# Fourier stage of a two-layer model: mixing and norm products as four groups of 32 output columns, the transform of 512 tokens as four column groups

## The chip, the core and the metric

The kernel runs on one core of a Trainium2 chip. Its engines work side by side and meet at semaphores: TensorE (PE, and PEld for its weight loads), VectorE (DVE), ScalarE (ACT), GpSimd (POOL) and SyncE (SP, which here only issues DMAs). The metric is the device time of one execution in microseconds (us).

## The reference

The whole model is two blocks over x of shape 16 x 16 x 16 x 256 (image, row, column, channel): a Fourier mixing and an expert stage, then an attention stage and another expert stage. The change lies in the first stage alone, which computes

```python
x = x + _L0_conv_ref(_ln_c(x), t, weights1, ke_weights, ke_bias)
# _ln_c: (v - mean) / sqrt(var + 1e-6) over the 256 channels
...
    w_temb = wt[..., 0] + 1j * wt[..., 1]              # per row t, column i, mode (16 modes)
    w = weights1[..., 0] + 1j * weights1[..., 1]       # per column i, output column o, mode
    x_ft = jnp.fft.rfft(x, axis=-1)[..., :MODES]
    out = x_ft * w_temb[None]
    out = jnp.einsum('btix,iox->btox', out, w)
    norm = jnp.einsum('tix,iox->tox', jnp.abs(w_temb), jnp.abs(w)) + 1e-12
    norm = jax.nn.relu(norm / C_CONST - 1.0) + 1.0
    out = out / norm[None]
    ...
    return jnp.fft.irfft(out_ft, n=L, axis=-1)
```

## The kernel before

The 4096 tokens lie as 32 tiles of 128 tokens (one tile is half an image: 8 rows of 16 columns). The Fourier stage is written out engine by engine in one block; each engine follows its own list in program order and waits at semaphores, so the order in the code is the order on the chip.

The steps, with the lines of the code before:

- SP loads x twice, in four chunks each: turned (`mix_xT`, channels on partitions, L1966) and as rows (`x_res`, L1968), alternately. Once the third chunk of rows is there it issues the loads of the first expert weights (`gate_raw`, L1973, and `up_raw`).
- `transform(o)` (PE, L2186), for eight blocks of 512 tokens: the forward transform. The stationary side is the table `dft` (128 channels x 32 values: 16 cosines, 16 sines), the moving side 512 tokens of `mix_xT`, over two halves of the channels. Blocks 0 and 1 need turned chunk 0, blocks 2 and 3 chunk 1, and so on.
- `copy_columns(o)` (ACT, L1992) copies the result to `mix_columns`, and `turn_columns(o)` (PE, L2194) turns it, so that tokens lie on partitions again (`mix_spec` in PSUM). PE's order is transform 0, transform 1, the small theta product, then for each block o: turn o, transform o+2. There are two banks for the results and two `mix_columns` buffers.
- ACT builds the block diagonal weights `mix_bd` 2 (magnitudes), 0 (real) and 1 (imaginary) from the small weights, eight activations each (L1983), between the copies; the square roots for the layer norm (`root`, L1996) stand between them too.
- DVE takes the layer norm's statistics (`gather_stats(0..3)`, L2044, one for each chunk of rows), the deviations (L2062 to L2066) after each `root`, then `normalise(half)` (L2071 to L2075, which waits until four, then eight blocks are turned) and `spectrum` (L2087 to L2091, the product with theta: once for half 0, then for half 1 in two groups of 8 modes).
- Norm products (PE, L2212): for each of 16 modes a 128 x 128 stationary block of `mix_bd` 2 against 2 moving columns.
- Mixing products (PE, L2220 and L2221): for each of 16 modes two products into the same 64 columns of `mix_mix`, with `mix_bd` 0 and 1 as 128 x 128 stationary blocks and 64 moving columns of the spectrum. They go in two groups of 8 modes; PE waits for the spectrum's groups, and DVE for the semaphore `mixed`.
- DVE, meanwhile: the norm's reciprocal, four `gate_low` pieces of the expert weights (L187; they need ACT's `gate_high`, L218), the scaling of mixing group 0 (L2162), four more `gate_low` pieces, the scaling of group 1.
- Then PE turns the scaled result (L2225), ACT and DVE split it in a high and a low part (`mix_turned`, L2028 and L187), PE does the inverse transform (L182 to L184, 96 products) and DVE adds it to `x_res` (L2174, 16 additions). With the last addition the stage ends, and the router of the first expert stage begins.

All products of this stage but the inverse transform are in f32. The trace shows each f32 matmul as two records on PE and two on PEld (a transpose is one); the counts below are records.

Of the kernel before, what the change touches and what calls it, by code (L numbers as in the profile page):

```python
# [15 lines left out]
ACT = mybir.ActivationFunctionType  # L16
# [7 lines left out]
P = 128  # L24
IMAGES, ROWS, COLS, C = 16, 16, 16, 256
TOKENS = IMAGES * ROWS * COLS
TILES = TOKENS // P
KC = C // P
HALVES = TILES // IMAGES
ROWS_T = ROWS // HALVES  # L30
MODES = 16
# [14 lines left out]
RING = 2  # L46
# [60 lines left out]
def build(nc, A, out):  # L107
    _, where = constants()
    ctx = ExitStack()
    with ctx:  # L110
# [12 lines left out]
        def sb(name, shape, dt=F32, on=ctx, side=None):  # L123
            return on.enter_context(nc.sbuf_tensor(name, shape, dt, side=side))
# [10 lines left out]
        def K(name, parts=P):  # L135
            kind, at, w = where[name]
            return konst[kind][0:parts, at:at + w]
# [1766 lines left out]
        with ExitStack() as on:  # L1904
# [5 lines left out]
            s = {n: sem(f"mix_{n}") for n in ("var", "sqrt", "rows", "columns", "dft", "chain",  # L1910
                                              "arg", "sin", "emb", "theta", "magnitude2", "magnitude", "block_diag",
                                              "spectrum", "mixed", "norm", "scaled", "turned", "turned_high", "turned_low", "row", "added")}
            with ExitStack() as held:
                xT = sb("mix_xT", [P, KC * TOKENS], on=held)
                bd = {r: sb(f"mix_bd{r}", [P, MODES * P], on=held) for r in (2, 0, 1)}
                place_tables("konst_mix", held)
                spectral = sb("mix_spectral", [P, COLS * MODES * 2 + 4 * MODES + ROWS], on=held)
                w_abs = sb("mix_wabs", [P, COLS * MODES], on=held)
                w_sq = sb("mix_wsq", [P, COLS * MODES], on=held)
                arg = sb("mix_arg", [2 * MODES, ROWS], on=held)  # L1920
                turns = sb("mix_turns", [2 * MODES, ROWS], on=held)
                emb = sb("mix_emb", [2 * MODES, ROWS], on=held)
                emb_x = sb("mix_embx", [2 * MODES, ROWS * COLS], on=held)
                theta = sb("mix_theta", [P, HALVES * 2 * MODES], on=held)
                theta_sq = sb("mix_theta_sq", [P, HALVES * MODES], on=held)
                theta_abs = sb("mix_theta_abs", [P, HALVES * MODES], on=held)
                columns = [sb(f"mix_columns{b}", [2 * MODES, 512], on=held) for b in range(RING)]
                spec = sb("mix_spec_sb", [P, MODES * 3 * TILES], on=held)
                raw = sb("mix_raw", [P, TILES * 2 * MODES], on=held)
                tmp = [sb(f"mix_tmp{b}", [P, HALF_T * MODES], on=held) for b in range(4)]  # L1930
                rnorm = sb("mix_rnorm", [P, HALVES * MODES], on=held)
                scaled = sb("mix_scaled", [P, TILES * 2 * MODES], on=held)
                stats_h = sb("mix_stats", [P, HALF_T * 6], on=held)
                twice_h, var_h, sqrt_h, rstd_h, newton_h, dc_h = (sb(f"mix_{n}", [P, HALF_T], on=held)
                                                                  for n in ("twice", "var_eps", "sqrt_v", "rstd", "newton", "dc"))
                turned = [sb(f"mix_turned{n}", [P, 8 * P], HALF, on=held) for n in range(2)]
                idft = [sb(f"mix_idft{n}", [P, C], HALF, on=held) for n in range(2)]
# [7 lines left out]
            bankT = [pb(f"mix_bankT{b}", 512, on=on) for b in range(RING)]  # L1945
            spec_ps = pb("mix_spec", TILES * 2 * MODES, on=on)
            mix_ps = pb("mix_mix", MODES * 2 * TILES, on=on)
            small_ps = pb("mix_small", 512, on=on)
# [28 lines left out]
            def _(act):  # L1977
# [10 lines left out]
                def copy_columns(o):  # L1988
                    act.wait_ge(s["rows"], o + 1)
                    if o >= RING:  # L1990
                        act.wait_ge(s["dft"], o - RING + 1)
                    nc.scalar.activation(columns[o % RING][:, :], bankT[o % RING][0:2 * MODES, :], ACT.Copy).then_inc(s["columns"], 1)  # L1992

                def root(half):
                    act.wait_ge(s["var"], half + 1)
# [181 lines left out]
            def _(pe):  # L2177
                dft = K("dft").rearrange("p (k f) -> p k f", k=KC)

                def transform(o):  # L2180
                    if o % 2 == 0:
                        pe.wait_ge(loads[f"xt{o // 2}"], 16)
                    if o >= RING:
                        pe.wait_ge(s["columns"], o - RING + 1)
                    for kc in range(KC):
                        last = nc.tensor.matmul(bankT[o % RING][0:2 * MODES, :], dft[:, kc, :], xT[:, kc * TOKENS + o * 512:kc * TOKENS + (o + 1) * 512],  # L2186
                                                start=(kc == 0), stop=(kc == KC - 1))
                    last.then_inc(s["rows"], 1)

                def turn_columns(o):  # L2190
                    pe.wait_ge(s["columns"], o + 1)
                    for t in range(4):
                        j = o * 4 + t
                        last = nc.tensor.transpose(spec_ps[:, j * 32:(j + 1) * 32], columns[o % RING][:, t * P:(t + 1) * P], K("ident", 2 * MODES)[:, 0:2 * MODES])  # L2194
                    last.then_inc(s["dft"], 1)
                pe.wait_ge(loads["konst_mix"], 16)
                transform(0)
                transform(1)
# [1 line left out]
                for h in range(HALVES):  # L2200
                    last = nc.tensor.matmul(small_ps[:, h * 32:(h + 1) * 32], emb_x[:, h * P:(h + 1) * P], ke, start=True, stop=True)
# [7 lines left out]
                ta = theta_abs[:, :].rearrange("p (h m) -> p m h", h=HALVES)  # L2209
                pe.wait_ge(s["magnitude"], 2)  # L2210
                for m in range(MODES):
                    last = nc.tensor.matmul(small_ps[:, 128 + m * HALVES:128 + (m + 1) * HALVES], bd[2][:, m * P:(m + 1) * P],  # L2212
                                            ta[:, m, :], start=True, stop=True)
                last.then_inc(s["norm"], 1)
                pe.wait_ge(s["block_diag"], 3)
                for g in range(2):
                    pe.wait_ge(s["spectrum"], 2 + g)
                    for m in range(g * GROUP_M, (g + 1) * GROUP_M):
                        dst = mix_ps[:, m * 64:(m + 1) * 64]
                        nc.tensor.matmul(dst, bd[0][:, m * P:(m + 1) * P], spec[:, m * 96 + 32:m * 96 + 96], start=True, stop=False)  # L2220
                        last = nc.tensor.matmul(dst, bd[1][:, m * P:(m + 1) * P], spec[:, m * 96:m * 96 + 64], start=False, stop=True)  # L2221
                    last.then_inc(s["mixed"], 1)
                pe.wait_ge(s["scaled"], 2 * HALVES)
                for g in range(8):
                    last = nc.tensor.transpose(bankT[g // 4][:, g % 4 * P:(g % 4 + 1) * P], scaled[:, g * P:(g + 1) * P],  # L2225
                                               K("ident"))
# [153 lines left out]
```

## Time and profile before

| | us |
|---|---|
| median of three runs | 1118.08 (1117.77 to 1118.6) |
| the profiled execution, whole time | 1117.34 |
| its span in the trace | 1115.3 |
| PE busy | 960.4 (86%) |
| DVE busy | 617.2 (55%) |
| ACT busy | 521.8 (47%) |
| Fourier stage, to the end of its last addition | 65.8 |

The times in the rows are from the start of the span. A timeline row merges like instructions that follow one another: start, length from the first start to the last end, engine, line, operation, names, count, and in brackets the idle time ahead and what ended it. The busy shares are means over stages with very different limits: what this change is worth is read from the first 66 us, and from what follows a shift of their end.

### The profile page before, as it was taken

How to read it: one execution, taken by the hardware profiler on the slowest of the kernel's cores; microseconds unless marked ns; L12 is line 12 of the kernel's file. 1: busy time of each engine (PE TensorE's matmuls, PEld its weight loads, DVE VectorE, ACT ScalarE, POOL GpSimd, SP SyncE). 2: the span in 40 equal slices, each digit the busy share in tenths (PEclk: the TensorE clock that was granted, in tenths of full speed). 3: DMA queues.
4: the chain of work that ended last, by engine and by line, in shares of the span. 5: the costliest groups of instructions: out<-in, count | busy, mean ns of one | idle time of the engine just before them, and what ended most of it. 6: DMA issues, size and time to landing. Idle time of an engine off the chain costs nothing. (4 is left out here: it accounts for less than half of the span.)

```text
span 1115.3 us, 19881 instructions
## 1 busy us (share of the span) xinstructions
PE 960.4 (86%) x5702; PEld 797.9 (72%) x5702; DVE 617.2 (55%) x1714; ACT 521.8 (47%) x1336; POOL 268.2 (24%) x274
## 2 busy tenths in 40 slices
PE   6866579999999999995568898998755799998999
PEld 2743368888888888885345666676544699997998
DVE  6887643232332323322856677766888355555776
ACT  6527354343443434443234433433335466667774
POOL 0000022121221212102773200000000445443775
PEclk9558659999999999998689999999555799999999
DMA  9544401111111111113743111112230344443655
GB/s 384 246 152 151 151 29 48 58 52 53 53 52 58 49 56 53 52 42 111 230 141 95 57 39 39 38 39 76 86 141 1 123 136 140 138 133 116 191 155 150
DMA packets 63236, 114.72 MB, mean 103 GB/s; under 512 B 9698, under 2 KB 43124, under 8 KB 62132
## 3 DMA queue, kind: packets, MB, share of 16 engines
q1 hardware_dynamic: 49908, 77.74, 19.8%
q0 software_dynamic: 12960, 35.41, 11.0%
q8 instruction: 55, 0.90, 0.3%
q10 hardware_dynamic: 288, 0.47, 0.1%
q14 instruction: 25, 0.20, 0.1%
HBM read 73.98 MB, written 39.59 MB: 102 GB/s over the span
## 5 line engine op out<-in xcount | busy, mean ns | idle before, releaser
L601 POOL DMA_INDIRECT experts_rows_sb<-h_rows,choices x142 | 134.3, 946 | 711.5 <-POOLq L429 382.9
L796 DVE TENSOR_TENSOR experts_a_sb<-experts_a_sb,experts_bankU 128x512 f32<-128x512 f32 x71 | 48.9, 689 | 225.3 <-PE experts_bankU L184 225.3
L747 ACT ACTIVATE experts_a_sb<-experts_bankG 128x512 f32<-128x512 f32 (+1 forms) x142 | 69.6, 490 | 92.5 <-PE experts_bankG L184 92.4
L738 ACT ACTIVATE experts_hT<-experts_bankH 128x256 fp32r<-128x256 f32 x142 | 54.2, 382 | 90.5 <-PE experts_bankH L664 90.4
L760 ACT ACTIVATE experts_y_sb<-experts_bankY 128x256 f32<-128x256 f32 x142 | 54.6, 384 | 86.9 <-PE experts_bankY L181 66.8
L1185 POOL DMA_INDIRECT attn_y<-y_rows,choices x64 | 64.9, 1015 | 90.4 <-POOLq L121 38.2
L182 PE MATMUL attn_bankC<-attn_padded,attn_w_high 128*128 128x512 f32 x144 | 68.1, 473 | 18.1 <-ACT attn_feat L1471 15.9
L917 POOL DMA_INDIRECT shared_y<-y_rows,choices x64 | 68.8, 1074 | 38.4 <-POOLq L556 19.2
L181 PE MATMUL experts_bankY<-down_plain,experts_aT_plain 128*128 x284 | 72.9, 379 | 0.0
L187 DVE TENSOR_TENSOR experts_aT<-experts_bankA,experts_aT 128x256 fp32r<-128x256 f32 x142 | 59.6, 420 | 22.9 <-ACT experts_aT L755 22.9
L671 PE MATMUL experts_bankA<-konst_sb,experts_a_sb 128*128 128x128 f32 x426 | 69.9, 273 | 1.7 <-DVE experts_aT L187 1.7
L187 DVE TENSOR_TENSOR experts_hT<-experts_bankH,experts_hT 128x256 fp32r<-128x256 f32 x142 | 59.8, 421 | 18.7 <-ACT experts_hT L738 18.7
L664 PE MATMUL experts_bankH<-konst_sb,experts_rows_sb 128*128 128x128 f32 x284 | 55.6, 278 | 16.4 <-issue 14.2
L182 PE MATMUL experts_bankG<-gate_high,experts_hT 128*128 x142 | 69.5, 490 | 0.0
L184 PE MATMUL attn_bankC<-attn_padded,attn_w_low 128*128 128x512 f32 x144 | 62.7, 436 | 0.0
L183 PE MATMUL attn_bankC<-attn_padded,attn_w_high 128*128 128x512 f32 x144 | 62.7, 435 | 0.0
L796 DVE TENSOR_TENSOR experts_a_sb<-experts_a_sb,experts_bankG 128x256 f32<-128x256 f32 x71 | 29.9, 421 | 57.9 <-ACT experts_a_sb L747 57.9
L664 PEld LDWEIGHTS experts_bankH<-konst_sb,experts_rows_sb 128*128 128x128 f32 x284 | 37.4, 143 | 26.8 <-issue 17.5
L184 PE MATMUL experts_bankG<-gate_high,experts_hT 128*128 x142 | 56.6, 398 | 0.0
L183 PE MATMUL experts_bankG<-gate_low,experts_hT 128*128 x142 | 56.3, 396 | 0.0
L184 PE MATMUL experts_bankU<-up_high,experts_hT 128*128 x142 | 55.7, 393 | 0.0
L182 PE MATMUL experts_bankU<-up_high,experts_hT 128*128 x142 | 55.7, 392 | 0.0
(368 smaller groups left out, 2723.3 us busy)
## 6 DMA issues: line engine op xcount, KB each, us to landing
y_rows<-experts_y_sb SPq DMA_DIRECT2D x142, 128.0 KB, 1.7
h_rows<-xn SPq DMA_DIRECT2D x32, 256.0 KB, 2.1
mix_xT<-in_xt SPq DMA_DIRECT2D x4, 1024.0 KB, 12.2
x_res<-in_x SPq DMA_DIRECT2D x4, 1024.0 KB, 14.1
gate_raw<-in_L_ffn_gate_w SPq DMA_DIRECT2D x2, 2048.0 KB, 12.9
up_raw<-in_L_ffn_up_w SPq DMA_DIRECT2D x1, 4096.0 KB, 24.7
x_rows<-x_res SPq DMA_DIRECT2D x16, 256.0 KB, 2.5
x_res<-x_rows SPq DMA_DIRECT2D x8, 512.0 KB, 4.6
```

Source lines behind the costliest of these rows:

```text
L181: return nc.tensor.matmul(out, left[0], right[0], start=start, stop=stop)
L182: nc.tensor.matmul(out, left[0], right[0], start=start, stop=False)
L183: nc.tensor.matmul(out, left[0], right[1], start=False, stop=False)
L184: return nc.tensor.matmul(out, left[1], right[0], start=False, stop=stop)
L187: return eng.tensor_tensor(low, whole, high.bitcast(F32), ALU.subtract)
L601: nc.gpsimd.indirect_dma_start(rows[t % DEPTH][:, :], None, h_dram, bass.IndirectOffsetOnAxis(ap=ids_i[:, t:t + 1], axis=0)).then_inc(s_ro ...
L664: last = nc.tensor.transpose(bankH[:, kc * P:(kc + 1) * P], rows[i % DEPTH][:, kc * P:(kc + 1) * P], K("ident"))
L671: last = nc.tensor.transpose(bankA[:, k * P:(k + 1) * P], a_sb[i % RING][:, k * P:(k + 1) * P], K("ident"))
L747: nc.scalar.activation(a_sb[i % RING][:, :], bankG[i % RING][:, 0:hidden], ACT.Silu if gate is not None else ACT.Relu).then_inc(s["act"], 1)
L796: nc.vector.tensor_tensor(a_sb[i % RING][:, :], a_sb[i % RING][:, :], bankU[i % RING][:, 0:hidden], ALU.mult).then_inc(s["a"], 1)
L917: nc.gpsimd.indirect_dma_start(routed[u % DEPTH][:, :], None, y_dram, bass.IndirectOffsetOnAxis(ap=pos_i[:, t + k * TILES:t + k * TILES + ...
L1185: nc.gpsimd.indirect_dma_start(y_in[u % Y_RING][:, :], None, y_dram, bass.IndirectOffsetOnAxis(ap=pos_i[:, j + k * TILES:j + k * TILES + 1 ...
```

## The change

Three groups of matmuls are cut into narrower ones that write different 32-partition strips of PSUM, which is to say that they occupy different groups of 32 columns of the TensorE array:

- A transform of 512 tokens (32 output partitions, 512 moving columns) becomes four of 128 tokens, whose results stand one above the other on partitions 0 to 31, 32 to 63, and so on. So `mix_columns` is 128 x 128 and no longer 32 x 512, ACT's copy is of that shape, and one 128 x 128 transpose takes the place of four.
- Each norm product (128 stationary columns) becomes four of 32 stationary columns.
- Each mixing product (128 stationary columns, 64 moving) becomes four of 32 stationary columns, with the same 64 moving columns. The order is real, four strips, then imaginary, four strips.

The waits, the other engines' lists and all DMAs are as before.

```diff
@@ -1924,7 +1924,7 @@
-                columns = [sb(f"mix_columns{b}", [2 * MODES, 512], on=held) for b in range(RING)]
+                columns = [sb(f"mix_columns{b}", [P, P], on=held) for b in range(RING)]
@@ -1989,7 +1989,7 @@
-                    nc.scalar.activation(columns[o % RING][:, :], bankT[o % RING][0:2 * MODES, :], ACT.Copy).then_inc(s["columns"], 1)
+                    nc.scalar.activation(columns[o % RING][:, :], bankT[o % RING][:, 0:P], ACT.Copy).then_inc(s["columns"], 1)
@@ -2183,16 +2183,15 @@
                     for kc in range(KC):
-                        last = nc.tensor.matmul(bankT[o % RING][0:2 * MODES, :], dft[:, kc, :], xT[:, kc * TOKENS + o * 512:kc * TOKENS + (o + 1) * 512],
-                                                start=(kc == 0), stop=(kc == KC - 1))
+                        for t in range(4):
+                            at = kc * TOKENS + o * 512 + t * P
+                            last = nc.tensor.matmul(bankT[o % RING][t * 2 * MODES:(t + 1) * 2 * MODES, 0:P], dft[:, kc, :], xT[:, at:at + P],
+                                                    start=(kc == 0), stop=(kc == KC - 1))
                     last.then_inc(s["rows"], 1)
 
                 def turn_columns(o):
                     pe.wait_ge(s["columns"], o + 1)
-                    for t in range(4):
-                        j = o * 4 + t
-                        last = nc.tensor.transpose(spec_ps[:, j * 32:(j + 1) * 32], columns[o % RING][:, t * P:(t + 1) * P], K("ident", 2 * MODES)[:, 0:2 * MODES])
-                    last.then_inc(s["dft"], 1)
+                    nc.tensor.transpose(spec_ps[:, o * P:(o + 1) * P], columns[o % RING][:, :], K("ident")).then_inc(s["dft"], 1)
@@ -2209,16 +2208,18 @@
                 for m in range(MODES):
-                    last = nc.tensor.matmul(small_ps[:, 128 + m * HALVES:128 + (m + 1) * HALVES], bd[2][:, m * P:(m + 1) * P],
-                                            ta[:, m, :], start=True, stop=True)
+                    for t in range(0, P, 32):
+                        last = nc.tensor.matmul(small_ps[t:t + 32, 128 + m * HALVES:128 + (m + 1) * HALVES], bd[2][:, m * P + t:m * P + t + 32],
+                                                ta[:, m, :], start=True, stop=True)
                 last.then_inc(s["norm"], 1)
...
                     for m in range(g * GROUP_M, (g + 1) * GROUP_M):
-                        dst = mix_ps[:, m * 64:(m + 1) * 64]
-                        nc.tensor.matmul(dst, bd[0][:, m * P:(m + 1) * P], spec[:, m * 96 + 32:m * 96 + 96], start=True, stop=False)
-                        last = nc.tensor.matmul(dst, bd[1][:, m * P:(m + 1) * P], spec[:, m * 96:m * 96 + 64], start=False, stop=True)
+                        for r, at in ((0, m * 96 + 32), (1, m * 96)):
+                            for t in range(0, P, 32):
+                                last = nc.tensor.matmul(mix_ps[t:t + 32, m * 64:(m + 1) * 64], bd[r][:, m * P + t:m * P + t + 32], spec[:, at:at + 64],
+                                                        start=(r == 0), stop=(r == 1))
                     last.then_inc(s["mixed"], 1)
```

On TensorE, from the start of the stage, the list stood as follows before (partitions x columns of the result, then how many in a row; the first and the last of the repeating part are shown):

```order
L2186 MATMUL mix_bankT<-mix_xT,konst_mix_sb 32x512 x4
L2201 MATMUL mix_small<-mix_spectral,mix_embx 128x32 x2
L2194 MATMUL mix_spec<-konst_sb,mix_columns 128x32 x4
L2186 MATMUL mix_bankT<-mix_xT,konst_mix_sb 32x512 x2
...
L2194 MATMUL mix_spec<-konst_sb,mix_columns 128x32 x8
L2212 MATMUL mix_small<-mix_theta_abs,mix_bd 128x2 x16
L2220 MATMUL mix_mix<-mix_spec_sb,mix_bd 128x64
L2221 MATMUL mix_mix<-mix_spec_sb,mix_bd 128x64
```

and now:

```order
L2188 MATMUL mix_bankT<-mix_xT,konst_mix_sb 32x128 x16
L2200 MATMUL mix_small<-mix_spectral,mix_embx 128x32 x2
L2194 MATMUL mix_spec<-konst_sb,mix_columns 128x128
L2188 MATMUL mix_bankT<-mix_xT,konst_mix_sb 32x128 x8
...
L2194 MATMUL mix_spec<-konst_sb,mix_columns 128x128 x2
L2212 MATMUL mix_small<-mix_theta_abs,mix_bd 32x2 x64
L2221 MATMUL mix_mix<-mix_spec_sb,mix_bd 32x64 x128
```

No step has changed its place among the others. The transforms went from 16 matmuls to 64, the turns from 32 to 8, the norm products from 16 to 64 and the mixing products from 32 to 128.

## Rows read from the trace of the kernel before

**Rows 1.** Timeline, DVE, 0 to 75 us: start, length, engine, line, operation

```profile
15.35 2.71 DVE L2044 BATCH_NORM_STATS2 mix_stats<-x_res 128x6 f32<-128x256 f32 x8
...
20.28 0.25 DVE L2062 RECIPROCAL mix_rstd<-mix_sqrt_v 128x16 f32<-128x16 f32 x1 [0.56 <-ACT mix_sqrt_v L1996]
...
22.45 0.17 DVE L2071 SCALAR_TENSOR_TENSOR mix_dc<-means,mix_spec 128x16 f32<-128x16 f32 x1 [1.08 <-PE mix_spec L2194]
...
26.30 5.30 DVE L2044 BATCH_NORM_STATS2 mix_stats<-x_res 128x6 f32<-128x256 f32 x16
...
39.05 4.63 DVE L187 TENSOR_TENSOR gate_low<-gate_raw,gate_high 128x1024 fp32r<-128x1024 f32 x4
44.03 0.76 DVE L2162 TENSOR_TENSOR mix_scaled<-mix_mix,mix_rnorm 128x256 f32<-128x256 f32 x2 [0.34 <-PE mix_mix L2221]
...
50.86 0.76 DVE L2162 TENSOR_TENSOR mix_scaled<-mix_mix,mix_rnorm 128x256 f32<-128x256 f32 x2 [1.53 <-PE mix_mix L2221]
```

**Rows 2.** Timeline, PE, 0 to 60 us

```profile
7.91 5.70 PE L2186 MATMUL mix_bankT<-mix_xT,konst_mix_sb 128*32 128x512 f32 x8 [7.91 <-DMA mix_xT<-in_xt]
...
26.66 1.90 PE L2186 MATMUL mix_bankT<-mix_xT,konst_mix_sb 128*32 128x512 f32 x4
...
29.60 4.24 PE L2212 MATMUL mix_small<-mix_theta_abs,mix_bd 128*128 128x2 f32 x32
36.94 0.66 PE L2220 MATMUL mix_mix<-mix_spec_sb,mix_bd 128*128 128x64 f32 x2 [3.09 <-DVE mix_spec_sb L2091]
...
51.67 1.97 PE L2225 MATMUL mix_bankT<-konst_sb,mix_scaled 128*128 128x128 f32 x8 [0.85 <-DVE mix_scaled L2162]
```

**Rows 3.** Timelines, PE and PEld, around existing column-grouped products and one turn

```profile
703.41 0.65 PE L1361 MATMUL attn_bankX<-moe_xT,router_sb 128*32 128x128 f32 x16
...
703.41 0.38 PEld L1361 LDWEIGHTS attn_bankX<-moe_xT,router_sb 128*32 128x32 f32 x16 [0.43 <-issue]
...
799.57 1.08 PE L1361 MATMUL attn_bankX<-moe_xT,router_sb 128*32 128x128 f32 x16
...
574.26 1.08 PE L1234 MATMUL attn_bankQ<-attn_feat,qk_w 128*32 128x256 f32 x8
...
29.24 0.32 PEld L2194 LDWEIGHTS mix_spec<-konst_sb,mix_columns 32*128 32x128 f32 x4 [0.43 <-ACT mix_columns L1992]
```

**Rows 4.** Timeline, ACT, 0 to 75 us

```profile
14.14 5.04 ACT L1983 ACTIVATE mix_bd<-mix_wabs,konst_mix_sb 128x256 f32<-128x256 f32 x8
19.09 1.04 ACT L1992 ACTIVATE mix_columns<-mix_bankT 32x512 f32<-32x512 f32 x2
20.05 0.20 ACT L1996 ACTIVATE mix_sqrt_v<-mix_var_eps 128x16 f32<-128x16 f32 x1
...
35.22 7.67 ACT L218 ACTIVATE gate_high<-gate_raw 128x1024 fp32r<-128x1024 f32 x8
```

**Rows 5.** L1489: ns min/median/max of a copy of 128 x 128 from PSUM

```profile
L1489 ACT ACTIVATE moe_logits_t<-attn_bankX x8: 258/277/312, 706.1 to 834.1; 128x128 f32<-128x128 f32 x8
```

**Rows 6.** Tiles `mix_xT`, `x_res`, `gate_raw`: load issues (ns, first and last start), landing

```profile
L1966 SPq DMA_DIRECT2D mix_xT<-in_xt x4: 551/558/670, 1.2 to 5.1; - x4
...
DMA to landing us min/median/max: 6.6/12.2/17.9
...
L1968 SPq DMA_DIRECT2D x_res<-in_x x4: 582/600/662, 1.9 to 5.7; - x4
...
DMA to landing us min/median/max: 8.4/14.1/19.8
...
L1973 SPq DMA_DIRECT2D gate_raw<-in_L_ffn_gate_w x2: 328/380/433, 20.4 to 20.8; - x2
...
DMA to landing us min/median/max: 10.3/12.9/15.5
```

**Rows 7.** Busy time by stretch: PE, PEld, DVE, ACT, POOL, granted clock, DMA

```profile
34.00:66.00 32.00, 26.76 (x168) 25.91 (x168) 26.82 (x50) 10.09 (x13) 0.00 (x0) 0.50 0.31 132
...
84.00:124.00 40.00, 29.70 (x132) 13.83 (x130) 27.69 (x74) 25.61 (x49) 0.00 (x0) 0.79 0.43 158
```

## The prediction

> **What bounds the kernel now.** I read the waits and timelines of the first 66 us, engine by engine, since nothing behind the Fourier stage is edited. The stage ends with DVE's additions, so the question is which waits of DVE end late because of TensorE. DVE's timeline has four that matter [rows 1]: 0.56 us for ACT's square root at 20.28, 1.08 us for the turned transform at 22.45, 0.34 us for mixing group 0 at 44.03, 1.53 us for mixing group 1 at 50.86. Together 3.51 us. Between them DVE works without a pause, and mixing itself starts at 36.94 because DVE's spectrum was late, not because TensorE was [rows 2]. So the 13.9 us of mixing (36.94 to DVE's release at 50.86) and the transforms are worth to the stage only these waits, however fast they get; behind them DVE is the bound.
>
> **Do column groups run side by side?** The trace holds the same construction twice. The router product of the attention stage (L1361) has four groups of 32 output columns, 128 moving columns, two channel halves: the shape and order of the new transform. Its 16 records take 0.65 us [rows 3]; one after another, at the pace that 512 moving columns give today (1.90 us for four records [rows 2], so about 0.45 us each, 0.11 us for 128 columns), they would take 16 x 0.11 = 1.8. At the lower clock they take 1.08: less the last one's 0.42, that is 0.66 us for three steps, 0.22 a round of four. L1234 does it with two different weight slices (eight records of 256 columns in 1.08 us) [rows 3]. So four groups at a time is what I take.
>
> **Transform, copy, turn.** A transform goes from 1.90 to about 0.65 us, or 1.08 at the lower clock; the first two now take 5.70 for both [rows 2] and would take about 2.2. A copy goes from 0.52 us (two in 1.04 [rows 4]) to about 0.28 [rows 5]. A turn, four small transposes now (loads 0.32 us [rows 3]), becomes one of 128 x 128; I allow it the same 0.4 us. What that frees is limited by the loads [rows 6]: the turned chunks land at 7.9 (1.2 + 6.6) and 23.0 (5.1 + 17.9), so the ones between at about 12.9 and 17.9; the rows at 10.3 and 25.5, so about 15.4 and 20.4 between.
> ACT's copies 0 and 1 now end at 14.14, and the first block diagonal starts there [rows 4]. After: the copies are done by about 10.6, the block diagonal by 15.6, copies 2 and 3 by 16.3. TensorE turns block 2, does transform 4 when its chunk lands (17.9, ending by 19.0 at the lower clock), and turns block 3 by 19.5.
> DVE's second statistics start at 15.35, which is the landing of their chunk, so nothing ahead of it helps. They and the variances end near 19.0 as before; ACT, now idle, gives the square root at 19.25 and not at 20.25. DVE still does its two `idft` steps, which in its timeline stand between variances and deviations and end at 19.71; then the deviations, which took 1.09 us from 20.28 (now 19.75 to 20.84), and block 3 is turned by then. Normalising starts at 20.85, not 22.45. **Term 1: 1.6 us.**
> Does it last to the mixing? The third and fourth statistics follow, 5.30 us in one piece [rows 1], now from 24.7; chunk three is there at 20.4, chunk four at 25.5, ahead of its use at 27.35. The second square root needs ACT free at 31.0; ACT's list up to it (root, theta, two halves of a block diagonal at 2.6, four copies, another 2.6) ends near 28.6. The last block diagonal ends at 33.8, ahead of the spectrum at 35.2. The norm products (4.24 us now) can start at 26.5 and are needed at 36.6: they cost nothing unless they take over 10 us. Mixing starts at 35.3.
>
> **Mixing.** Today 64 records at 0.217 us each (13.9 / 64). The clock is at 1.2 GHz there, 0.50 granted [rows 7]. A transpose of 128 moving columns has the same pace (1.97 us for eight, less the last one's overlap [rows 2]), so it is the loading of 128 stationary columns that sets 0.217, and 64 moving columns need half of it. Cut in four: 64 rounds of four records, each round 0.11 us (64 of 128 columns, whose round is 0.22 [rows 3]); the loads are a quarter as wide, and 16 of them went in 0.38 us beside the matmuls [rows 3]. So 7.0 us in all, 3.5 a group. Cost bounds from the rows: 0.024 us a record (the 703.41 burst: 0.38 / 16) to 0.11 (no overlap of streams); I take 0.11 / 4 = 0.028, since the router row at the lower clock has just that form.
> DVE then does the reciprocal until 37.45, four `gate_low` until 42.1 (4.63 us), and finds group 0 ready (38.8). Scaling to 42.8, four more to 47.4, group 1 ready (42.3), scaling ends at 48.15, where it was 51.62. ACT's `gate_high` starts at 33.8 in place of 35.22 [rows 4]; its fifth piece, at 37.6, needs the second gate load, there at 36.3 (20.8 + 15.5 [rows 6]). So **term 2: 0.34 + 1.53 = 1.87 us**; it needs group 0 within 6.8 us and group 1 within 12.1 of the start, 0.047 us a record. What bounds next is DVE alone.
>
> **Sum.** 1.6 + 1.87 = 3.5 us. The turn, the split, the inverse transform and the 16 additions follow as before, at the lower clock as before, and the router starts as soon as they end; its loads are issued then or have landed. I find nothing in the stages behind that would absorb a shift. The profiled execution is 1117.34 us (span 1115.3 and 2.04 around it); less 3.5 it is 1113.9. The median of the runs is 0.74 above it: 1118.08 - 3.5 = **1114.6**.
> One thing can shift it: in 84 to 124 us the granted clock goes up and down, 0.79 in the mean, over 29.7 us of PE work [rows 7]. A different alignment that moves this mean by 0.04 is worth 29.7 x 0.04 / 0.79 = 1.5 us either way.
>
> **The rivals.**
> *Records cost their issue, about 60 ns each* (no gain). All rows of side-by-side groups are bursts of 8 to 16 records behind a wait, which may have stood ready in a queue. Mixing is 256 records in one stream, and no stretch of the trace shows that many short ones. The smallest steady pace of narrow products is the turn's: four loads in 0.32 us with 0.14 for the last, 61 ns apart [rows 3]. At that, 256 records take 15.6 us: mixing ends at 50.9, as now, term 1 is used up, and 1118.1 stays. For it: nothing longer than 16 is shown. Against: that pace goes with loads of 128 columns, and the new ones have 32.
> The Trainium skill, in "TensorE: Matmul & The Clock Gate", section "Wait — 56ns, not 53.3ns?", has a floor of about 25 ns between matmul starts, and about 62 ns for each when the sequencer's own program decodes them. An estimate from that page: 256 x 25 ns = 6.4 us by the first, 256 x 62 ns = 15.9 us by the second. The turn's 61 ns pace is near the second, the router burst's 24 ns near the first, and no run here tells yet which holds for a long stream.
> *The groups do not overlap in mixing at all* (slower). Here the four strips share their moving data and differ in weights; the router product has it the other way round. At 0.11 us a record 256 take 28 us: mixing ends at 63.3 and not at 50.8, +12.5 us, so 1130.6. It decides from 15.5 us (35.3 to 50.8), 60 ns a record: above that the kernel is slower than before. Against: L1234, with two weight slices.
> *Loads are the bound and four narrow ones cost one wide one.* The round stays 0.217 us, group 0 ends at 42.3, group 1 at 49.2: DVE waits again, the stage keeps term 1 and 0.1 more. 1116.4. Against: 16 loads in 0.38 us is 0.10 for four at 2.4 GHz, which is no clear gain over one wide load by itself; but these were paced by their matmuls.
> *The clock comes back* as mixing gets denser. Turns and inverse transform then start faster: 1.97 us for the eight turns goes to about 1.1, and the first addition to about 1.3 us earlier in all; 1113.3. Against: TensorE would idle from 42.3 to 48.2.
>
> **How the numbers follow.** Forecast 0.62 (1114.6, own range 1112.8 to 1116.4 by the alignment); clock comes back 0.06; loads bound 0.12 (1116.4); issue bound 0.10 (1118.1); no overlap 0.05 (1130.6); 0.05 that the shift is given back behind the stage for a reason I do not see (1117 to 1119). The range from 1111.6 (clock back, and alignment) to 1117.9 leaves out the slower cases and about half of the issue bound one. A measurement of this kernel can tell about 0.2%, 2.2 us: faster is below 1115.8. Most of the forecast (0.55) and the clock case (0.06), with a little of the loads case (0.04), lie there: 0.65; within 0.2%: 0.27; slower: 0.08.
>
> **What would show it.** Right: L2188 blocks of 16 records in 0.65 to 1.1 us; DVE's waits at L2071, L2162 (twice) gone; normalising near 20.9; mixing's first record near 35.3 and its end near 42.3; scaling done near 48.2; last addition ending near 62.3. Wrong: a mixing stream longer than 12 us, which would show as waits of DVE at L2162; the four records of a round not starting together; a norm stream of over 10 us; or a stage that ends at 62.3 with a later stage that starts its steady part no earlier.

## The result and the profile after

| | before | changed |
|---|---|---|
| median of 15 runs, us | 1117.77 (1116.11 to 1120.03) | 1114.12 (1111.36 to 1116.63) |
| ratio to before | | 0.9965, 95% interval 0.9956 to 0.9975 |
| span of the profiled execution | 1115.3 | 1111.3 |
| last addition of the Fourier stage ends | 65.8 | 62.2 |

The kernel became faster by 0.35% (3.9 us by the ratio, 3.65 by the medians). Forecast was 3.5 us, 1114.6.

The stage in the trace of the changed kernel. First DVE's timeline, the steps that answer to [rows 1]: start, length, line, operation, and in brackets the wait ahead of it, where there was one.

```profile
20.90 0.17 DVE L2071 SCALAR_TENSOR_TENSOR mix_dc<-means,mix_spec 128x16 f32<-128x16 f32 x1
...
37.50 4.63 DVE L187 TENSOR_TENSOR gate_low<-gate_raw,gate_high 128x1024 fp32r<-128x1024 f32 x4
42.05 0.74 DVE L2162 TENSOR_TENSOR mix_scaled<-mix_mix,mix_rnorm 128x256 f32<-128x256 f32 x2
...
47.25 0.75 DVE L2162 TENSOR_TENSOR mix_scaled<-mix_mix,mix_rnorm 128x256 f32<-128x256 f32 x2
...
62.53 2.71 DVE L379 BATCH_NORM_STATS2 stats<-x_res 128x6 f32<-128x256 f32 x8 [0.32 <-PEq L1904]
```

Three of the four waits of [rows 1] that the forecast wanted gone stand here as steps without a bracket: L2071 and both L2162; the fourth, for the first square root, is gone too (the reciprocal starts at 19.79, right behind the `idft` step). Normalising starts at 20.90 and not at 22.45, the first scaling at 42.05 and not at 44.03, the second at 47.25 and not at 50.86. The last row is the first step of the next stage; 0.32 us before it the additions ended, at 62.21. The same row of the kernel before gives 65.82:

```profile
66.14 2.71 DVE L379 BATCH_NORM_STATS2 stats<-x_res 128x6 f32<-128x256 f32 x8 [0.32 <-PEq L1904]
```

That is 3.61 us, and the loads had come 0.15 us later this time (first transform at 8.06, not 7.91).

ACT, the first square root, which in [rows 4] stood at 20.05 behind two copies and now waits for DVE's variance:

```profile
19.24 0.22 ACT L1996 ACTIVATE mix_sqrt_v<-mix_var_eps 128x16 f32<-128x16 f32 x1 [3.38 <-DVE mix_var_eps L2057]
```

TensorE, the rows that answer to [rows 2]:

```profile
8.06 1.94 PE L2188 MATMUL mix_bankT<-mix_xT,konst_mix_sb 128*32 128x128 f32 x32 [8.06 <-DMA mix_xT<-in_xt]
...
18.07 1.08 PE L2188 MATMUL mix_bankT<-mix_xT,konst_mix_sb 128*32 128x128 f32 x16 [2.06 <-DMA mix_xT<-in_xt]
...
26.43 1.25 PE L2212 MATMUL mix_small<-mix_theta_abs,mix_bd 128*32 128x2 f32 x80
28.82 0.82 PE L2212 MATMUL mix_small<-mix_theta_abs,mix_bd 128*32 128x2 f32 x48 [1.15 <-issue]
35.38 4.34 PE L2221 MATMUL mix_mix<-mix_spec_sb,mix_bd 128*32 128x64 f32 x208 [5.74 <-DVE mix_spec_sb L2091]
42.95 0.88 PE L2221 MATMUL mix_mix<-mix_spec_sb,mix_bd 128*32 128x64 f32 x48 [3.24 <-issue]
48.05 1.97 PE L2226 MATMUL mix_bankT<-konst_sb,mix_scaled 128*128 128x128 f32 x8 [4.22 <-DVE mix_scaled L2162]
```

The first 32 records are two transforms in 1.94 us (5.70 before). The later ones take 1.08 for 16, where [rows 2] has 1.90 for a transform; 1.08 and not 0.65 is the length at the lower clock [rows 3]. So TensorE, with less to do, stayed at 1.2 GHz in the stage's first part, where it had gone up before: the first clock record of the trace, in both at the full clock, begins at 38.0 us here and began at 12.1 us before. The transforms now wait for the loads instead, as the bracket at 18.07 says. Norm and mixing products each show one pause put down to "issue": 1.15 us after 80 norm records, 3.24 us after 208 mixing records. Between the pauses mixing is quick; by stretch (length, PE busy and its records, then PEld, DVE, ACT, POOL, clock, DMA share, GB/s):

```profile
35.40:38.00 2.60, 2.60 (x100) 2.60 (x104) 2.46 (x10) 2.60 (x4) 0.00 (x0) 1.00 1.11 479
38.20:39.70 1.50, 1.50 (x110) 1.35 (x99) 1.50 (x2) 1.50 (x3) 0.00 (x0) 1.00 1.06 459
```

100 records in 2.6 us are 0.104 us a round of four; 110 in 1.5 us are 0.055. The clock column says 1.00 in both rows, but for the first it says nothing: the view counts time without a clock record as full, and the first record runs from 38.0 to 44.9 us. That the first row is at the lower clock is read from its pace: the products-alone run below, recorded at 0.50 all through mixing, took 3.00 us for 104 records, 0.115 a round. Mixing took 8.45 us in all (35.38 to 43.83), 5.2 of work and 3.24 of pause.

### The profile page after: what moved, and what is told of

The parts are those of the page before. It is cut to its first block and busy times, and to the rows that moved or that the text cites. A ratio compares the mean times of both kernels' runs of the same rounds, so it can differ in the third digit from the quotient of the medians.

```text
span 1111.3 us, 20601 instructions
## 1 busy us (share of the span) xinstructions
PE 940.1 (85%) x6062; PEld 787.8 (71%) x6062; DVE 615.6 (55%) x1714; ACT 519.2 (47%) x1336; POOL 268.3 (24%) x274
```

## The experiments

All experiments are compared by the end of the Fourier stage, which is the start of the next stage's first step (L379) less its 0.32 us: 65.8 us before, 62.2 changed. The whole time is told where enough runs were made. The kernels of five experiments ran once (1112.2 to 1113.3 us, the doubled one 1117.1), and since single executions of the changed kernel lie up to 5.3 us apart, nothing is read from those times.

**One part at a time: the transform alone.**

```diff
-                        for r, at in ((0, m * 96 + 32), (1, m * 96)):
-                            for t in range(0, P, 32):
-                                last = nc.tensor.matmul(mix_ps[t:t + 32, ...], bd[r][:, m * P + t:m * P + t + 32], spec[:, at:at + 64], ...)
+                        dst = mix_ps[:, m * 64:(m + 1) * 64]
+                        nc.tensor.matmul(dst, bd[0][:, m * P:(m + 1) * P], spec[:, m * 96 + 32:m * 96 + 96], start=True, stop=False)
+                        last = nc.tensor.matmul(dst, bd[1][:, m * P:(m + 1) * P], spec[:, m * 96:m * 96 + 64], start=False, stop=True)
```

(and the norm products whole in the same way.)

> Only the transform, its copy and its turn are cut in four; norm and mixing products are whole, as before. My theory (each part takes away its own waits of VectorE): the waits at L2062 and L2071 go, mixing starts near 35.4 us instead of 36.9, lasts 13.9 us as before, VectorE still waits about 0.3 and 1.5 us for mixing at L2162, and the stage ends near 64.3 us (65.8 before, 62.2 with the whole change). Time 1.6 us below the kernel before, ratio 0.9986. Rival (the gain is the faster mixing alone and the transforms were covered): stage end 65.8, ratio 1.000.

DVE and, in the second fence, TensorE's norm products:

```profile
42.65 0.76 DVE L2162 TENSOR_TENSOR mix_scaled<-mix_mix,mix_rnorm 128x256 f32<-128x256 f32 x2 [0.34 <-PE mix_mix L2220]
...
49.48 0.76 DVE L2162 TENSOR_TENSOR mix_scaled<-mix_mix,mix_rnorm 128x256 f32<-128x256 f32 x2 [1.53 <-PE mix_mix L2220]
...
64.76 2.71 DVE L379 BATCH_NORM_STATS2 stats<-x_res 128x6 f32<-128x256 f32 x8 [0.32 <-PEq L1904]
```

```profile
26.43 6.83 PE L2211 MATMUL mix_small<-mix_theta_abs,mix_bd 128*128 128x2 f32 x32
```

The two waits for mixing are 0.34 and 1.53 us, the same as in [rows 1], and everything stands about 1.4 us earlier: stage end 64.44. The norm products took 6.83 us at the lower clock (4.24 in [rows 2]) and still ended before mixing. The time was 0.9995 of before (0.9983 to 1.0007), which tells 1.6 us neither from 0 nor from 2. So the same kernel ran once more:

> The same kernel as e1_transform_only once more, on another stretch of chip time, since its 0.55 us below the kernel before (interval from 1.9 below to 0.8 above) did not tell 1.6 from 0. Theory A (the 1.4 to 1.6 us at the stage's end pass through): ratio 0.9986. Theory B (they are given back behind the stage): 1.000.

```profile
64.56 2.71 DVE L379 BATCH_NORM_STATS2 stats<-x_res 128x6 f32<-128x256 f32 x8 [0.32 <-PEq L1904]
```

Stage end 64.24, ratio 0.998 (0.997 to 0.9989). The mean of the two is some 1.4 us. That agrees with a gain that passes through, and one such comparison alone could not tell it from nothing.

**The products alone.** Transform, copy and turn as before the change.

> Only the norm and mixing products are cut in four; transform, copy and turn are as before. My theory: mixing starts at 36.9 us as before, its 256 records take 7 us plus at most one pause of about 3 us in the supply of instructions, VectorE's two waits at L2162 go, and the stage ends near 64.0 us. Time 1.9 us below the kernel before, ratio 0.9983. Rival (the gains of the two parts overlap, since VectorE could make up a late start later): the stage ends at 62.2 us with one part alone.

```profile
43.67 0.75 DVE L2162 TENSOR_TENSOR mix_scaled<-mix_mix,mix_rnorm 128x256 f32<-128x256 f32 x2
...
48.88 0.75 DVE L2162 TENSOR_TENSOR mix_scaled<-mix_mix,mix_rnorm 128x256 f32<-128x256 f32 x2
...
64.16 2.71 DVE L379 BATCH_NORM_STATS2 stats<-x_res 128x6 f32<-128x256 f32 x8 [0.32 <-PEq L1904]
```

```profile
36.98 4.28 PE L2222 MATMUL mix_mix<-mix_spec_sb,mix_bd 128*32 128x64 f32 x152 [6.10 <-DVE mix_spec_sb L2091]
44.26 3.00 PE L2222 MATMUL mix_mix<-mix_spec_sb,mix_bd 128*32 128x64 f32 x104 [2.99 <-issue]
```

No wait at L2162; mixing starts at 36.98 as before and has a pause of 2.99 us, in another place. Stage end 63.84, 2.0 us earlier; ratio 0.998 (0.997 to 0.999), 2.2 us. The two parts take away different waits, and their gains at the stage's end (1.4 and 2.0) add up to nearly the 3.6 of the whole.

**Norm products whole, the rest changed.**

```diff
-                    for t in range(0, P, 32):
-                        last = nc.tensor.matmul(small_ps[t:t + 32, ...], bd[2][:, m * P + t:m * P + t + 32], ...)
+                    last = nc.tensor.matmul(small_ps[:, ...], bd[2][:, m * P:(m + 1) * P], ...)
```

> The changed kernel with the norm products whole again (128 x 2, 16 of them). My theory: they are off the path either way; they take 4 to 7 us from 26.4 and end by 33.3, ahead of mixing at 35.4; stage end 62.2 us as with the whole change. The instruction list before mixing is shorter by 96 records, so if the pause sits at a fixed place in the list it moves 96 records later, to the end of mixing or out of it. Rival: the whole norm products delay mixing and the stage ends 1 us or more later.

```profile
26.46 6.83 PE L2211 MATMUL mix_small<-mix_theta_abs,mix_bd 128*128 128x2 f32 x32
35.58 4.92 PE L2220 MATMUL mix_mix<-mix_spec_sb,mix_bd 128*32 128x64 f32 x176 [2.28 <-DVE mix_spec_sb L2091]
43.40 1.99 PE L2220 MATMUL mix_mix<-mix_spec_sb,mix_bd 128*32 128x64 f32 x80 [2.90 <-issue]
```

```profile
62.74 2.71 DVE L379 BATCH_NORM_STATS2 stats<-x_res 128x6 f32<-128x256 f32 x8 [0.32 <-PEq L1904]
```

Stage end 62.42, and mixing starts as in the changed kernel: the split norm products bring nothing. The pause did not move 96 records later but came after 176, not 208. Counted from the start of TensorE's list, the changed kernel has 128 records of transforms, 4 of theta, 8 turns and 128 of norm ahead of mixing, so its two pauses stand after record 220 (140 + 80) and 476 (268 + 208). Here 172 records stand ahead, and the pause is after 348. The products alone: 32 + 4 + 32 + 128 ahead, and 152 more make 348 as well. So there is a grid, 220, 348, 476, with 128 records between; which of its points shows a pause differs.

**Does the order among the strips matter?** Two matmuls for one strip in a row:

```diff
-                        for r, at in ((0, m * 96 + 32), (1, m * 96)):
-                            for t in range(0, P, 32):
+                        for t in range(0, P, 32):
+                            for r, at in ((0, m * 96 + 32), (1, m * 96)):
```

> The changed kernel, with the mixing products in the order strip, then real and imaginary, so that two matmuls for the same strip of 32 columns stand in a row. Theory A (only neighbours for different strips overlap, in program order): four records in a row share a strip and take turns, so a mode takes up to 16 x 0.107 us at the lower clock; mixing lasts 14 to 28 us, and the stage ends 0 to 13 us later than the kernel before. Theory B (each strip has its own queue and program order among strips doesn't matter): 7 us as in the changed kernel, stage end 62.2 us.

```profile
35.30 4.37 PE L2221 MATMUL mix_mix<-mix_spec_sb,mix_bd 128*32 128x64 f32 x208 [6.05 <-DVE mix_spec_sb L2091]
43.15 0.93 PE L2221 MATMUL mix_mix<-mix_spec_sb,mix_bd 128*32 128x64 f32 x48 [3.48 <-issue]
```

```profile
62.46 2.71 DVE L379 BATCH_NORM_STATS2 stats<-x_res 128x6 f32<-128x256 f32 x8 [0.32 <-PEq L1904]
```

Theory A falls: 208 records in 4.37 us as in the changed kernel, stage end 62.14. With two matmuls, four records, of one strip behind each other the strips still run side by side. Why that is so, no run shows.

**How wide must a strip be?** Two of 64 columns:

```diff
-                            for t in range(0, P, 32):
-                                last = nc.tensor.matmul(mix_ps[t:t + 32, ...], bd[r][:, m * P + t:m * P + t + 32], ...)
+                            for t in range(0, P, 64):
+                                last = nc.tensor.matmul(mix_ps[t:t + 64, ...], bd[r][:, m * P + t:m * P + t + 64], ...)
```

> The changed kernel, with norm and mixing products cut in two groups of 64 columns and not in four of 32 (the transform stays in four). Theory A (loads of different strips run side by side, so a round lasts as long as its longest part): a round is two records, its load is 64 columns (0.107 us at the lower clock) and its stream 64 columns (0.107 us), so mixing's 128 records take 64 rounds of 0.107, 7 us as with four strips, with half the records and so no pause inside it or a shorter one; stage end 62.2 us. Theory B (the gain comes from each strip's own stream): 128 records at the pace of the whole products, 0.217 us a round, 13.7 us; VectorE waits at L2162 for 1.5 us and the stage ends near 64 us.

```profile
35.20 6.61 PE L2221 MATMUL mix_mix<-mix_spec_sb,mix_bd 128*64 128x64 f32 x128 [5.38 <-DVE mix_spec_sb L2091]
```

```profile
62.35 2.71 DVE L379 BATCH_NORM_STATS2 stats<-x_res 128x6 f32<-128x256 f32 x8 [0.32 <-PEq L1904]
```

128 records in 6.61 us, 0.103 us a round of two, and no pause. So two strips give what four give: a round costs as much as its longest part, and with 64 stationary and 64 moving columns the two parts are alike. Whole (0.217 a round) the 128 stationary columns set the pace. The norm products show the loading by itself, since they have only 2 moving columns. In this run they stand as

```profile
26.24 3.58 PE L2212 MATMUL mix_small<-mix_theta_abs,mix_bd 128*64 128x2 f32 x64
```

which is 0.112 us a round of two. Whole they took 0.213 (6.83 us for 32 records) and in four strips 0.062 (1.25 us for 80), all at the pace of the lower clock. So loads of different strips do run side by side, a load goes with its number of columns, and from two strips on it is mixing's 64 moving columns that hold its round at 0.10. Half the instructions made it the shorter stream of the two, 6.6 us against 8.45 with the pause. Stage end 62.03: DVE does not ask for it sooner.

**What is the pause?** In the pause of the changed kernel (39.7 to 43.0 us) the DMA queues were (packets, MB, share of 16 engines):

```profile
q1 hardware_dynamic: 41, 1.34, 95.6%
q8 instruction: 1, 0.02, 1.9%
```

An instruction packet goes through, beside the packets of the big weight loads; TensorE, with nothing to wait for in the program, stands still. To take the big load away:

```diff
+                sp.wait_ge(s["mixed"], 2)
                 sp.dma_start(up0_raw[:, :], A["L0_ffn_up_w"], max_dma_last_dim=32768).then_inc(loads["up0"], 16)
```

> The changed kernel, with the 4 MB load of up_raw issued only when mixing is done (so that only the two gate loads, until about 36 us, run beside it). It is for the pause of 3.2 us in mixing, at the end of which an instruction packet had gone through the DMA rings (40.43 us, 2.5 us ahead of the restart). Theory A (the packet stands behind the weight load's packets): the pause shrinks to under 1.5 us. Theory B (it is the fetch itself, asked for too late): the pause stays above 2 us with idle rings. The time says little: the stage end stays 62.2 us, and up_raw lands about 54 us, ahead of its use at 68.

```profile
35.40 6.26 PE L2222 MATMUL mix_mix<-mix_spec_sb,mix_bd 128*32 128x64 f32 x256 [6.01 <-DVE mix_spec_sb L2092]
```

The pause is gone, all 256 records in 6.26 us. The instruction packet shows why. Between 35.4 and 40.3 us, where the changed kernel has none (its packet starts at 40.4), this run has one, which starts at 38.3:

```profile
q8 instruction: 1, 0.02, 1.1%
```

So without the load the same block came 2 us sooner, while TensorE was still busy. One thing differs besides the load: the clock went up at 40.0 us and not at 38.0, so the stream was a little slower (24 ns a record). That alone does not take the pause away: the products-alone run had the lower clock all through mixing, with the load beside it, and paused for 2.99 us. Then a stream twice as long:

```diff
-                        for r, at in ((0, m * 96 + 32), (1, m * 96)):
+                        for r, at in ((0, m * 96 + 32), (1, m * 96)) * 2:
```

> The changed kernel with every mixing product done twice (the second pass writes the same result again): 512 records. Theory A (a pause of 2 to 3 us comes back every 256 records, since supply can't follow a pace of 0.027 us): group 0 ends at 43.8 us, group 1 near 52.7; VectorE waits about 1.7 and 3.7 us at L2162, and the stage ends near 67.6 us, 5.4 above the changed kernel. Theory B (one pause, owed to the weight loads that end at 46 us): group 1 ends near 50 us and the stage near 65. Theory C (no slack in mixing at all, a doubled stream costs its full 7 us and pauses): 69 us or later.

```profile
35.28 4.56 PE L2221 MATMUL mix_mix<-mix_spec_sb,mix_bd 128*32 128x64 f32 x208 [6.00 <-DVE mix_spec_sb L2091]
43.13 1.99 PE L2221 MATMUL mix_mix<-mix_spec_sb,mix_bd 128*32 128x64 f32 x128 [3.29 <-issue]
47.13 1.99 PE L2221 MATMUL mix_mix<-mix_spec_sb,mix_bd 128*32 128x64 f32 x128 [2.01 <-issue]
51.14 0.88 PE L2221 MATMUL mix_mix<-mix_spec_sb,mix_bd 128*32 128x64 f32 x48 [2.01 <-issue]
```

```profile
44.08 0.76 DVE L2162 TENSOR_TENSOR mix_scaled<-mix_mix,mix_rnorm 128x256 f32<-128x256 f32 x2 [2.04 <-PE mix_mix L2221]
...
52.08 0.76 DVE L2162 TENSOR_TENSOR mix_scaled<-mix_mix,mix_rnorm 128x256 f32<-128x256 f32 x2 [2.71 <-PE mix_mix L2221]
...
67.37 2.71 DVE L379 BATCH_NORM_STATS2 stats<-x_res 128x6 f32<-128x256 f32 x8 [0.32 <-PEq L1904]
```

The pauses come back at every 128 records (476, 604 and 732 of the list) and not at every 256, as this run's theory A had it: 3.29 us beside the load and 2.01 us twice after it (from 45.1 us on the rings carry next to nothing). The instruction packets start at 40.6, 44.3, 48.3 and 52.3 us, one for every 128 records, and TensorE goes on 2.5 to 2.9 us after the start of one. So of the two theories on the late load each was half right: the traffic lengthens the pause, but at the full clock, where 128 records take 1.99 us, the supply is too slow without any traffic: 128 records every 4.0 us, 0.031 us each. The doubled stream also shows how much slack mixing has: 256 more records with two more pauses make mixing 8.3 us longer (16.7 against 8.45) and the stage 4.8 us (end 67.05), through waits of 2.04 and 2.71 at L2162.
The Trainium skill, "Runtime: NRT & Kernel Launch", section "Instruction fetch mechanics", says that instructions come in blocks of 16 KiB or 256, and that the fetch is hidden since the sequencer dispatches more slowly than the blocks come. With a load and a matmul for each record, 128 records are 256 instructions, so the spacing agrees with the block. That the fetch is hidden holds in the run with the late load (24 ns a record), and does not hold for the changed kernel's stream and the doubled one, by 2.0 to 3.3 us a block.

**What bounds next?** By the theory it is DVE's own list: mixing ends at 43.8 and is asked for at 47.25. So DVE's `gate_low` pieces go behind the scalings, 2, 3, 2, 1 of them and not 4, 4:

```diff
                 for g in range(2):
-                    for piece in range(g * GATE_PIECES // 2, (g + 1) * GATE_PIECES // 2):
+                    for piece in ((0, 1), (2, 3, 4))[g]:
                         halves0.low(dve, piece)
...
+                for piece in (5, 6):
+                    halves0.low(dve, piece)
                 for g in range(2):
                     dve.wait_ge(s["turned_high"], g + 1)
...
+                halves0.low(dve, 7)
                 for n in range(IMAGES):
```

> The changed kernel, with VectorE's eight gate_low pieces in another order: two before the first scaling, three before the second, two before it splits the turned result, one before the additions (4, 4, 0, 0 so far). My theory (VectorE's own list is the bound since the change, with mixing ready 3.4 us before it is asked for): the second scaling starts near 44.0 us instead of 47.25, the turns and the split run beside the last pieces, and the additions end near 60.0 us instead of 62.2: 2.2 us below the changed kernel, ratio to the kernel before 0.9945. Rival (mixing, or its pause, is late for the earlier scaling): a wait at L2162 of over 1 us and a stage that ends at 61 us or later.

```profile
39.89 0.75 DVE L2162 TENSOR_TENSOR mix_scaled<-mix_mix,mix_rnorm 128x256 f32<-128x256 f32 x2
...
44.09 0.75 DVE L2162 TENSOR_TENSOR mix_scaled<-mix_mix,mix_rnorm 128x256 f32<-128x256 f32 x2
...
59.71 2.71 DVE L379 BATCH_NORM_STATS2 stats<-x_res 128x6 f32<-128x256 f32 x8 [0.32 <-PEq L1904]
```

The second scaling starts at 44.09, the stage ends at 59.39, and the ratio to before is 0.9936 (0.9919 to 0.9953), median 1110.5: better than both kernels. The same order without the cut products:

> The kernel before (nothing cut), with VectorE's gate_low pieces in the order 2, 3, 2, 1 instead of 4, 4. My theory (scaling first helps only since mixing is short): VectorE waits 2.6 us more or less at each L2162, until 44.0 and 50.9 us as before, and does three pieces behind the second scaling that it did ahead of it; the stage ends near 66.5 us, 0.7 us later than the kernel before, ratio 1.0006. Rival (the new order is worth its 2 us by itself): stage end 63.5 us, ratio 0.998.

```profile
44.60 0.75 DVE L2162 TENSOR_TENSOR mix_scaled<-mix_mix,mix_rnorm 128x256 f32<-128x256 f32 x2 [2.62 <-PE mix_mix L2224]
...
51.43 0.76 DVE L2162 TENSOR_TENSOR mix_scaled<-mix_mix,mix_rnorm 128x256 f32<-128x256 f32 x2 [2.67 <-PE mix_mix L2224]
...
67.06 2.71 DVE L379 BATCH_NORM_STATS2 stats<-x_res 128x6 f32<-128x256 f32 x8 [0.32 <-PEq L1904]
```

Waits of 2.62 and 2.67 us, stage end 66.74, ratio 0.9994 (0.9979 to 1.0008). The order is worth its 2.8 us only once mixing is short. And with two strips, so without the pause:

> The changed kernel with VectorE's pieces in the order 2, 3, 2, 1 and norm and mixing products in two groups of 64 columns. My theory: mixing has no pause and ends near 42.0 us instead of 44.0, but VectorE asks for it only at 44.1, so nothing is gained over the same order with four groups: stage end 59.5 us, ratio to the kernel before 0.9936 to 0.9945. Rival (fewer instructions help elsewhere too): ratio under 0.992.

```profile
35.31 5.60 PE L2224 MATMUL mix_mix<-mix_spec_sb,mix_bd 128*64 128x64 f32 x128 [5.37 <-DVE mix_spec_sb L2091]
```

Mixing ends at 40.9, stage end 59.07, ratio 0.993 (0.9916 to 0.9944), median 1110.95: no different from the same order with four strips, in which DVE did not wait for mixing either. The clock was still up at the turns here, so that they took 1.09 us and not 1.97, and that brought nothing in this order: in both runs the stage ends 15.30 us after the second scaling starts, since DVE has two `gate_low` pieces to do ahead of the split.

## Why the prediction was right, point by point

- **Groups side by side** (the step all rested on, [rows 3]): right. A round of four took 0.104 us at the lower clock, for which I took 0.11, and 0.055 at the full one. The norm products show the same for the loads alone.
- **Term 1, 1.6 us**: 1.55. The square root came at 19.24 (19.25 forecast), normalising started at 20.90 (20.85), mixing at 35.38 (35.3). The transform alone brings 1.4 at the stage's end.
- **Term 2, 0.34 + 1.53**: right in its place and 0.2 low. The second scaling ended at 48.00 and not at 51.62; less the 1.55 that is 2.07. In these rows a wait that goes takes some 0.1 us with it beyond its listed length: the first scaling came 0.43 earlier beside term 1, for a listed wait of 0.34, and without a wait it starts 0.08 us before the listed end of the step ahead of it (42.05 and 42.13).
- **Mixing in 7.0 us**: wrong, it took 8.45, and the forecast had room for it. It was 5.2 of work, since the clock went up in the middle (the rival "the clock comes back" was half true: it came, but was gone again by the turns, 1.97 us as before), and 3.24 of pause, which no step of mine had. The bound was 12.1 us for group 1, and that is why neither counted. Where the pause fell was luck: group 0 had only 6.8 us, and its 128 records took some 3.1, so a pause of 3.2 among them would have left 0.5 us (an estimate from these rows).
- **Issue at 60 ns a record**, the first rival: wrong as a pace, since 208 records came at 21 ns. But its reason, that bursts of 16 records cannot show what a long stream costs, was sound: the long stream pays in blocks. At 256 records and 8.45 us it is 33 ns each, under the 47 that term 2 allowed. Between the pauses it ran at 26 ns a record at the lower clock and 14 at the full one, so the turn's 61 ns was no floor, and neither was the burst's 24, the lower bound that I had taken.
- **No overlap in mixing**, and **loads are the bound**: wrong, by the timeline above and by two strips at the same pace as four.
- **The norm products cost nothing**: right, split or whole (6.83 us at the lower clock, ended 2 us ahead of mixing).
- **Nothing behind absorbs it, but the clock's alignment can shift 1.5 us**: right, and rather more than said. (The sums there are loose: the own range is 1.8 us either way where the working gives 1.5, and with 1.5 the clock case ends at 1111.8 and not 1111.6.) The first expert product on TensorE, by first and last start, in the order before, changed, transform alone, transform alone again:

```profile
L182 PE MATMUL experts_bankG<-gate_high,experts_hT x142: 388/476/791, 162.5 to 510.5; 128*128 x142
```

```profile
L182 PE MATMUL experts_bankG<-gate_high,experts_hT x142: 389/480/791, 157.8 to 505.7; 128*128 x142
```

```profile
L182 PE MATMUL experts_bankG<-gate_high,experts_hT x142: 389/477/789, 161.3 to 509.4; 128*128 x142
```

```profile
L182 PE MATMUL experts_bankG<-gate_high,experts_hT x142: 389/476/789, 159.0 to 506.7; 128*128 x142
```

From the stage's end to the first product it is 96.7, 95.6, 96.9 and 94.8 us. The last two are one program, with stage ends 0.2 us apart: 2.1 us of difference arise in the router stage alone. The 142 products then take 348 us in all four (347.7 to 348.1). The spans end 604.8, 605.6, 605.9 and 604.6 us behind the last of them. So of the changed profile's 4.0 us, 3.6 come from the stage, 1.1 from the router stage and -0.8 from behind, and only the first is the change's. That the router stage's spread is the clock's fits what happens at its end: in the two profiles of one program DVE's step at 115.36 and 115.25 us lies 0.11 apart and its step at 123.11 and 120.83 lies 2.28 apart, and the clock is low until 116.8 in the one and 113.9 in the other. But the mean granted clock from the stage's end to the first expert product is nearly the same in these two (0.75 and 0.76, both with the time ahead of the first record at 83 us counted as full), earlier differences of 1 us came and went beside waits for the `h_rows` store, and no run held the clock fixed: that stays open.

## What to carry to other kernels

Ask of a faster stage which waits of the engine behind it end with it, and add up only these; here 13.9 us of mixing, cut to 8.5, were worth 2.0, and the next 2.8 us lay in the order of that engine's own list, a change of which was worth nothing before (0.9994). In these f32 rows a matmul whose moving side is shorter than its stationary side is bound by the loading (0.213 us with 2 moving columns, 0.217 with 64, at 128 stationary ones); cutting the stationary columns into strips that run side by side helps until a strip is as narrow as the moving side is long, and further cuts only add instructions (0.103 us for mixing in two strips, 0.104 in four).

## What the runs showed that I had not expected

- A stream of short matmuls outruns its instruction supply: a pause at points 128 records apart, 2.0 us with idle DMA rings and 2.9 to 3.5 beside a big load, each ending 2.4 to 2.9 us after the start of an instruction packet. It disappeared with the load taken away (at 24 ns a record) or with half the records.
- The order of matmuls among strips made no difference, even with four records of one strip in a row (208 records in 4.37 us against 4.34).
- Cutting TensorE's work left it at the lower clock in the first part of the stage: transforms at 1.08 us where 0.65 was possible. It is the transforms' cut that does it: with the products alone cut the clock went up at 12.2 us as before, with the transform alone cut the trace has no clock record until 82.7. It cost nothing, since they wait for loads that come 5 us apart.
- Two profiles of one program lay 4.0 us apart in span (1115.3 and 1111.3), with everything up to the end of the stage within 0.2 us. Effects of 1 to 2 us are better read from the stage than from the whole time.
